# A graph layer with routed experts: the own products of all row tiles made in the first six steps

**Profile.** How to read it: one execution, slowest core, us unless ns; L and a number is a source line. 1 busy time by engine, 2 the same in 40 slices (tenths; PEclk the granted TensorE clock), 3 DMA queues, 4 the chain that set the end, 5 groups by cost and what they waited for, 6 DMA issues and landing times. The chain is left out here.

```text
span 874.4 us, 15177 instructions
## 1 busy us (share of the span) xinstructions
PE 696.1 (80%) x4670; PEld 645.8 (74%) x4670; DVE 431.6 (49%) x2240; ACT 226.3 (26%) x699; POOL 511.7 (59%) x521
## 2 busy tenths in 40 slices
PE   0167666789989888988898989888988878579983
PEld 0166656689979887987797978888978777469972
DVE  5426664556657455655573556455644553151110
ACT  4201101123312231223122322223222133124431
POOL 1477777777676667666766676667667522112211
PEclk9987777779999999999998999999999998689997
DMA  8984333566665656565655665665656544636641
GB/s 274 338 300 111 112 109 113 159 197 205 210 209 162 190 185 203 167 201 174 201 168 156 219 183 181 164 217 173 187 160 225 144 136 116 201 100 204 201 126 14
DMA packets 57778, 155.07 MB, mean 177 GB/s; under 512 B 10784, under 2 KB 35872, under 8 KB 50016
## 3 DMA queue, kind: packets, MB, share of 16 engines
q1 hardware_dynamic: 28992, 89.22, 29.7%
q0 software_dynamic: 28704, 64.83, 28.1%
HBM read 132.85 MB, written 21.16 MB: 176 GB/s over the span
## 5 line engine op out<-in xcount | busy, mean ns | idle before, releaser
L291 POOL DMA_INDIRECT G<-tab,idx x392 | 375.6, 958 | 145.6 <-issue 145.0
L862 PE MATMUL ps_agg<-S,G 128*128 128x128 f32 x1568 | 212.4, 298 | 42.4 <-DMA G<-tab,idx 42.4
L862 PEld LDWEIGHTS ps_agg<-S,G 128*128 128x128 f32 x1568 | 202.8, 211 | 47.0 <-DMA G<-tab,idx 46.7
L950 PE MATMUL ps_o<-w_sb,hid_t 128*128 x832 | 208.7, 408 | 11.4 <-DVE y L662 6.4
L795 ACT ACTIVATE hid_t<-ps_h,wx 128x128 f32<-128x128 f32 x416 | 119.0, 368 | 352.4 <-PE ps_h L934 352.4
L934 PE MATMUL ps_h<-xe_t,wx 128*128 128x128 f32 x1664 | 197.8, 278 | 2.8 <-issue 2.8
L934 PEld LDWEIGHTS ps_h<-xe_t,wx 128*128 128x128 f32 x1664 | 194.0, 193 | 5.0 <-issue 3.5
L950 PEld LDWEIGHTS ps_o<-w_sb,hid_t 128*128 128x128 f32 x832 | 167.1, 206 | 40.6 <-issue 16.6
L343 POOL DMA_INDIRECT out<-y,y_idx x52 | 83.2, 1600 | 167.4 <-DVE y L665 89.4
L662 DVE TENSOR_TENSOR y<-ps_o,wx 128x256 f32<-128x256 f32 x52 | 22.1, 425 | 237.0 <-PE ps_o L950 230.8
L495 DVE TENSOR_SCALAR S<-iota_f,rel,wgt_sb 128x128 f32<-128x128 f32 x392 | 127.5, 353 | 2.0 <-issue 2.0
(11 more groups left out here) (111 smaller groups left out, 484.8 us busy)
## 6 DMA issues: line engine op xcount, KB each, us to landing
wx<-W1x SPq DMA_DIRECT2D x52, 1158.0 KB, 6.1
w_sb<-W SPq DMA_DIRECT2D x8, 1024.0 KB, 14.9
xe<-buckets SPq DMA_DIRECT2D x52, 129.0 KB, 2.4
G<-tab,idx POOLq DMA_INDIRECT x392
xs<-x SPq DMA_DIRECT2D x5, 640.0 KB, 9.3
tab<-wx SPq DMA_DIRECT2D x5, 640.0 KB, 3.4
out<-xs SPq DMA_DIRECT2D x25, 128.0 KB
buckets<-pad SPq DMA_DIRECT2D x8, 129.0 KB, 2.6
```

The lines of the kernel that those rows point to most:

```text
L291: pool.indirect_dma_start(out=to, out_offset=None, in_=tab, in_offset=bass.IndirectOffsetOnAxis(ap=at, axis=0)).then_inc(done, 16)
L862: last = pe.matmul(ps_agg[:, g % 2, d * P:(d + 1) * P], G[:, s * D + d * P:s * D + (d + 1) * P], S[:, s * P:(s + 1) * P], start=(k == 0 an ...
L950: last = pe.matmul(ps_o[:, 0, 0:D], hid_t[:, (k * KH + j) * P:(k * KH + j + 1) * P], w2_sb[:, ds(e * (KH * D) + j * D, D)], start=(j == 0) ...
```

**Starting point.**

| | before |
|---|---|
| time, median of 3 runs | 878.73 us (877.36 to 878.99) |
| the profiled execution: its time, and its span | 876.16 us, 874.4 us |
| busy: TensorE, its weight loads, VectorE, ScalarE, GpSimd | 696.1, 645.8, 431.6, 226.3, 511.7 us |
| gathers (L291, GpSimd) | 392, mean 958 ns |
| scatters to buckets (L331), additions to the output (L343) | 50, mean 987 ns; 52, mean 1600 ns |
| own product (L883, TensorE) | 100 matmul records, mean 384 ns, pipelined |
| neighbour product (L886, TensorE) | 100 matmul records, mean 379 ns, pipelined |
| TensorE from 100 to 200 us: busy per 25 us, granted clock | 16.4 to 22.3 us, 0.73 to 0.80 |
| TensorE from 200 to 250 us: busy, granted clock | 24.88 and 25.00 of 25 us, 1.00 |
| GpSimd from 100 to 200 us: busy per 25 us, instructions | 18.9 to 19.2 us, 20 to 21 |

**Task.**

```python
def layer(x, src, dst, edge_weight, ...):            # x: 3125 x 256, 50000 edges sorted by dst
    xn = layernorm(x)
    h = xn @ w_nbr
    agg = segment_sum(edge_weight[:, None] * h[src], dst)
    x = x + agg + xn @ w_own + bias                  # xn @ w_own is the "own product"
    xt = layernorm(x)
    top_p, top_idx = top_k(softmax(xt @ Wr + br), 2) # 8 experts
    weights = top_p / top_p.sum(-1)
    xe = layernorm(xt) * ln_g[e] + ln_b[e]
    y_e = gelu(xe @ W1[e] + b1[e]) @ W2[e] + b2[e]   # 256 -> 1024 -> 256
    return x + sum_over_2(weights * y_e)
```

**Change tried.** The own products leave the step of their row tile. Step 0 now makes those of tiles 0 to 4, steps 1 to 5 four each. They are transposed through bank ps_t and multiplied into bank ps_o, which the expert tiles use only from step 6 on, and VectorE adds each, after the bias, to the rows in SBUF. In every step the bank ps_x then takes the neighbour product alone, and VectorE adds it to the rows as before. The first expert tile waits until all own products are done.

```diff
--- before.py
+++ after.py
...
@@ -170,6 +171,10 @@
 
         x_v = x.rearrange("(g t p) d -> g p t d", g=NTG, p=P)
         xn_v = tab.rearrange("(g t p) d -> g p t d", g=NTG, p=P)
+
+        def own_of(i):
+
+            return range(0 if i == 0 else 4 * i + 1, 4 * i + 5) if i < LEAD else range(0)
 
         def tiles_of(i):
 
@@ -541,13 +546,17 @@
                                                       op0=ALU.add, op1=ALU.mult))
                 return r[:, 5:6], n
 
-            def with_bias(t):
+            def own_add(t):
+                at = xs[:, t * D:(t + 1) * D]
                 dve.wait_ge(own_ready, t + 1)
-                return step(dve.tensor_tensor(xs[:, t * D:(t + 1) * D], xs[:, t * D:(t + 1) * D], bias_sb[:, :], ALU.add))
-
-            def x1_and_z(t, n):
+                n = step(dve.tensor_tensor(at, at, bias_sb[:, :], ALU.add))
+                dve.wait_ge(own_done, t + 1)
+                after(n)
+                dve.tensor_tensor(at, at, ps_o[:, 0, 0:D], ALU.add).then_inc(own_added, 1)
+
+            def x1_and_z(t):
                 at = xs[:, t * D:(t + 1) * D]
-                after(n)
+                dve.wait_ge(own_added, t + 1)
                 dve.wait_ge(nbr_done, t + 1)
                 dve.tensor_tensor(at, at, ps_x[:, 0, 0:D], ALU.add).then_inc(x1_ready, 1)
                 dve.wait_ge(x1_ready, t + 1)
@@ -690,12 +699,13 @@
                 else:
                     for k in range(CG):
                         one_hot(3, k)
+                for t in own_of(i):
+                    own_add(t)
                 if 2 * i + 1 < NG:
                     add_group(2 * i + 1)
-                n = with_bias(i)
                 if a is not None:
                     rows_back(a)
-                x1_and_z(i, n)
+                x1_and_z(i)
 
             n = step(dve.tensor_tensor(pad_f[0:1, :], waiting[0:1, :], bucket_key[0:1, :], ALU.subtract))
             after(n)
@@ -749,8 +759,8 @@
             def own_copy(t):
                 act.wait_ge(own_tr, t + 1)
                 if t:
-                    act.wait_ge(nbr_done, t)
-                act.activation(own_t[:, :], ps_z[:, 0, 0:KD * P], ACT.Copy).then_inc(own_copied, 1)
+                    act.wait_ge(own_done, t)
+                act.activation(own_t[:, :], ps_t[:, 0, 0:KD * P], ACT.Copy).then_inc(own_copied, 1)
 
             def z_copy(t):
                 act.wait_ge(z_tr, t + 1)
@@ -796,7 +806,6 @@
                                    ps_h[:, j // 4, j % 4 * P:(j % 4 + 1) * P], ACT.Gelu,
                                    bias=wx[:, w * WX + AT_B1 + j:w * WX + AT_B1 + j + 1]).then_inc(m_g, 1)
 
-            own_rows(0)
             for i in range(NT + 1):
                 a, b = tiles_of(i)
                 if a is not None:
@@ -807,12 +816,11 @@
                 if a is not None:
                     gelu(a)
                     scaled(b)
-                if i < NT:
-                    own_copy(i)
-                if i + 1 < NT:
-                    own_rows(i + 1)
                 if i >= 1:
                     share(i - 1)
+                for t in own_of(i):
+                    own_rows(t)
+                    own_copy(t)
                 if a is not None:
                     gelu(b)
             for a in range(EARLY, SURE):
@@ -867,29 +875,35 @@
             def own_transpose(t):
                 pe.wait_ge(own_ready, t + 1)
                 if t:
-                    pe.wait_ge(z_copied, t)
+                    pe.wait_ge(own_copied, t)
                 for d in range(KD):
-                    last = pe.transpose(ps_z[:, 0, d * P:(d + 1) * P],
+                    last = pe.transpose(ps_t[:, 0, d * P:(d + 1) * P],
                                         xn_t[:, t % 2 * D + d * P:t % 2 * D + (d + 1) * P], ident[:, :])
                 last.then_inc(own_tr, 1)
 
+            def own_product(t):
+                pe.wait_ge(own_copied, t + 1)
+                if t:
+                    pe.wait_ge(own_added, t)
+                for d in range(KD):
+                    last = pe.matmul(ps_o[:, 0, 0:D], own_t[:, d * P:(d + 1) * P], wown_sb[:, d * D:(d + 1) * D],
+                                     start=(d == 0), stop=(d == KD - 1))
+                last.then_inc(own_done, 1)
+
             def products(t):
-                pe.wait_ge(own_copied, t + 1)
                 pe.wait_ge(group_added, min(2 * t + 2, NG))
                 if t:
                     pe.wait_ge(x1_ready, t)
                     pe.wait_ge(rank_taken, t)
                 for d in range(KD):
-                    pe.matmul(ps_x[:, 0, 0:D], own_t[:, d * P:(d + 1) * P], wown_sb[:, d * D:(d + 1) * D],
-                              start=(d == 0), stop=False)
-                for d in range(KD):
                     last = pe.matmul(ps_x[:, 0, 0:D], agg_v[:, t % 3, d, :], wnbr_sb[:, d * D:(d + 1) * D],
-                                     start=False, stop=(d == KD - 1))
+                                     start=(d == 0), stop=(d == KD - 1))
                 last.then_inc(nbr_done, 1)
 
             def z_transpose(t):
                 pe.wait_ge(z_ready, t + 1)
-                pe.wait_ge(own_copied, t + 1)
+                if t:
+                    pe.wait_ge(z_copied, t)
                 for d in range(KD):
                     last = pe.transpose(ps_z[:, 0, (KD + d) * P:(KD + d + 1) * P], z[:, d * P:(d + 1) * P], ident[:, :])
                 last.then_inc(z_tr, 1)
@@ -917,6 +931,8 @@
                 pe.wait_ge(xe_in[k], 16 * (a // NX + 1))
                 if a:
                     pe.wait_ge(m_xt, a)
+                else:
+                    pe.wait_ge(own_copied, NT)
                 for d in range(KD):
                     last = pe.transpose(ps_t[:, 0, d * P:(d + 1) * P], xe[:, k * ROW + d * P:k * ROW + (d + 1) * P],
                                         ident[:, :])
@@ -945,6 +961,7 @@
                     pe.wait_ge(m_yb, a)
                 else:
                     pe.wait_ge(w2_in, 16 * E)
+                    pe.wait_ge(own_added, NT)
                 for j in range(KH):
                     pe.wait_ge(m_g, KH * a + j + 1)
                     last = pe.matmul(ps_o[:, 0, 0:D], hid_t[:, (k * KH + j) * P:(k * KH + j + 1) * P],
@@ -966,10 +983,11 @@
                 if a is not None:
                     layer1(a)
                     rows_t(b)
-                if i < NT:
-                    own_transpose(i)
                 if i >= 1:
                     ranks(i - 1)
+                for t in own_of(i):
+                    own_transpose(t)
+                    own_product(t)
                 if 2 * i + 1 < NG:
                     group(2 * i + 1)
                 if a is not None:
```

More of the change, by code:

```diff
@@ L155, in gnn_moe @@
         s_ready, group_done, group_added = sem("s_ready"), sem("group_done"), sem("group_added")
-        own_ready, own_tr, own_copied, nbr_done, x1_ready, x1_out = (
-            sem("own_ready"), sem("own_tr"), sem("own_copied"), sem("nbr_done"), sem("x1_ready"), sem("x1_out"))
+        own_ready, own_tr, own_copied, own_done, own_added, nbr_done, x1_ready, x1_out = (
+            sem("own_ready"), sem("own_tr"), sem("own_copied"), sem("own_done"), sem("own_added"),
+            sem("nbr_done"), sem("x1_ready"), sem("x1_out"))
         z_ready, z_tr, z_copied, zn_scale, zn_ready = (
```

**After the run.** The kernel now needs 2.6% more time.

The changed kernel takes 901.08 us (median of 4, 898.48 to 901.81) against 878.05 us for the kernel before in the same comparison: ratio 1.0263, 95% interval 1.023 to 1.0297. The profiled execution has a span of 899.1 us, against 874.4.

What follows compares the result with a forecast made beforehand. The prediction took GpSimd to pace the later steps and TensorE's lengthened chain to delay the early ones: 878.7 + 14 - 4, or about 888, and 885 us allowing for a better clock; range 866 to 899.

Steps and rivals of the forecast that it cites:

- GpSimd paces the later steps: In the 19 later steps GpSimd, not TensorE, bounds; the roughly 1.4 us of TensorE time each loses mostly becomes waiting.
- a step's four own tiles take 8.5 us and make TensorE's early step 27.5 us: Between ranks and group: 2.1 us a tile, 7 us more than one tile before, lengthening a 20.4 us step.
- TensorE falls 24 us behind GpSimd's pace in five steps: Early steps: about 27.5 us for TensorE against 22.7 for GpSimd, nearly 5 us lost in each of five steps.
- the scatters tolerate about 10 us of this lag: Early steps: ranks come about 10 us before their scatter, so only the rest, about 14 us, stops the gathers.
- 14 were forecast: Early steps: the part of the 24 us lag that stops the gathers and isn't recovered, about 14 us.
- about 4 us come back where TensorE is full and in the last step: Around 200 to 250 us and in the last step, removed TensorE work returns about 4 us together.
- denser work may get a better clock: Allowance for a better clock with denser work, taking the forecast from about 888 to 885 us.
- eighteen instructions at 1.25 us: First six steps: 18 GpSimd instructions at about 1.25 us were said to make 22.7 us a step.
- the 32 of the group: Early steps: the next group after the ranks was said to run slowly, 6.47 us for 32 matmuls.

**Why the prediction was right in direction and too small.**

The loss, from 878 to 901 us, was forecast as one to 885 us, within 866 to 899. So the direction was right, and the time lay 2 us outside the range. Main cause: in the first six steps the four own tiles were put between the ranks and the second group, behind a wait of 5.3 us in which TensorE does nothing. That lengthened TensorE's early step from 21.6 to 28.1 us, past the 22.9 us in which GpSimd issues a step's gathers and scatters, and GpSimd came to wait 4.3 us for the row numbers of each tile from tile 1 on; 23.4 us were lost by tile 5. With the own tiles moved into that wait, in banks of their own, the kernel took 876.31 us against 875.99 before; with the banks of their own alone, in the old place, 899.69.

Point by point:

- That GpSimd paces the later steps, so that taking TensorE work out of them returns little, held. The scatters there come every 29.27 us, after 29.42 before. With that TensorE work put back the kernel took 897.54 us against 901.08, so it cost nothing; with no own product at all the late period is still 29.33 us. The Trainium skill ("Perfetto Trace Analysis", section "Identifying the Most-Contended Engine") says that the most-contended engine is the one with the highest occupancy, where TensorE is judged by its useful arithmetic as a share of the peak and by its share of weight loads. By the weight loads this case disagrees: from 250 to 650 us they fill 82% and GpSimd 69%, yet the 69% engine sets the pace, since 0.3 us before each of its transfers and about 3 us before every second addition are not counted as busy.
- That a step's four own tiles take 8.5 us and make TensorE's early step 27.5 us was nearly right by two errors that cancel. The four took 10.2 to 12.0 us, because the first products ran at 2.07 us and not the 1.1 that the own product of before had shown; the edge group behind them ran faster than expected, mostly 3.73 us and not 6.47. The steps came out at 27.2 us (30.0 for step 1, 28.9 for step 5).
- That TensorE falls 24 us behind GpSimd's pace in five steps was about right. The row numbers of tile 5 were ready 139.7 us after those of tile 0, which is 25.5 us more than five of GpSimd's periods of 22.85.
- The step that failed is that the scatters tolerate about 10 us of this lag. They tolerated 2.1 us, and so 23.4 us were lost where 14 were forecast. Ten us is about the distance from the row numbers to their scatter at tile 2 of the kernel before (10.7 us). But that distance was 5.9 us at tile 0 and grew by some 2.4 us a step, as TensorE's first steps of 20.4 to 20.8 us gained on GpSimd. In the changed kernel step 0, which the forecast counted at nothing, has five own tiles and makes the first row numbers 3.6 us later; so the distance starts at 2.4 us, it never grows, and it is gone at tile 1, which is scattered 4.4 us late. Every later scatter pays in full. With the own tiles moved ahead of the ranks the distance also started low, at 2.8 us, but it grew to 9.1 by tile 2, and nothing was lost.
- That about 4 us come back where TensorE is full and in the last step was wrong in sign at first: between tiles 5 and 7 another 2.6 us were lost, where an addition to the output waits 6.1 us and not 3.5, for a reason that stays open. By tile 22, 2.3 us came back. Together nothing.
- That denser work may get a better clock, worth 3 us of the forecast, failed: from 75 to 200 us the granted clock was 0.72, after 0.76. The work was added behind the wait, so the wait stayed, and the own tiles took over the low clock that follows it, where in the kernel before the second group had it.
- Slips in the arithmetic change nothing: 878.7 + 14 - 4 is 888.7, eighteen instructions at 1.25 us make 22.5 us, and the 32 of the group are records, of 16 matmuls.

How much of the loss the low clock makes isn't settled: the run that moved the own tiles also had a clock of 0.88 in that stretch. With four own tiles at 11.9 us and the group behind them at 4.4, both slow, a step took 29.5 us with the own tiles behind the wait and 24.4 with them in it, so the place alone is worth 5.2 us a step. At the fast duration four own tiles took 7.3 us in the run that moved them, 3.0 less than the 10.3 of the changed kernel; by that I estimate the step of 27.2 us, in its old place but at the full clock, at 24.2. Both are above GpSimd's 22.9, so the two act together: neither the better place at the low clock throughout nor the old place at the full clock was run, and by these figures each alone would have left part of the loss.

**What to carry to other kernels.**

Idle time of an engine can be filled only at the point of its program where it idles: here 5 us a step were free ahead of the ranks, and work put right behind them found none of it. Before moving work into a slack stage, set the new period of the in-order engine against the period of the engine that paces the stage, and count what lead the in-order engine has and loses; once the lead is gone each step pays in full. And before taking work off the busiest engine, look whether the pacing engine waits for it at all.

**What the runs showed of the hardware.**

The same 4670 matmul records took 13 us more of TensorE's time after the move: own product records that had run at 384 ns ran at 563, 16 us more in all, and their transposes and the second expert layer took 12.7 us more, while the edge groups took 19.4 us less. After a wait of some 5 us four records of an own product take 2.07 us, at a granted clock of 0.50; later in the same block they can take 1.13, at 1.00. With no such wait ahead, the run with the own tiles moved has whole blocks at 1.13, though also one at 2.07, after waits for gathered rows. The Trainium skill ("TensorE: Matmul & The Clock Gate", Part 1) names two levels of the clock, 1.2 GHz and 2.4 GHz. The trace has two levels too, 0.50 and 1.00, though the two durations differ by a factor of 1.8 and not 2.

GpSimd issues an indirect gather of 128 rows every 1.26 us (0.96 busy and 0.30 before it); the mean busy time is 958 to 961 ns in all six kernels. In the kernel before that rhythm, and not the share of busy time, sets both stages: 16 gathers and two scatters at 1.29 us make 22.7 of the 22.9 us of an early period, and with two additions at 1.6 us, and 0.3 and 3 us before them, it comes to 29.2 of the 29.4 us of a late one.
